# Mixing and spike stage: heads mixed inside the net's first matrix, spikes one round later, two norms written by ScalarE

## The edit

The stage is written out in full instead of looped. TensorE turns the heads of group g+1 ahead of block 4 of the first matrix and mixes them ahead of block 6; it turns x1 of group g+1, straight from `xs`, ahead of the last of the four tiles of the second matrix, whose first tile waits for each hidden block by itself. VectorE does the spikes of group g-1 after the norms of group g+1, and `y` has two buffers. The first norm is applied as subtract and multiply by gamma, then multiply by the root and add. The second and third norm are written by ScalarE, with a scale and a bias per row. Each norm has its own statistics and semaphores.

```diff
 def mix_and_spike(nc, io, mem, sem):
...
+        MIX_TURN, MIX = 4, 6
...
-        heads_out, x1 = sb("heads_out", [P, GT, D]), sb("x1", [P, GT, D])
-        y, count, rise, level = (sb(n, [P, GT, D]) for n in ("y", "count", "rise", "level"))
-        work = Names()
-        work.held = sem("c_held")
-        work.stats, work.moments = sb("c_stats", [P, GT, 6]), sb("c_moments", [P, GT, 2])
-        work.var, work.rstd = sb("c_var", [P, GT]), sb("c_rstd", [P, GT])
+        total, plain, heads_out = sb("total", [P, GT, D]), sb("plain", [P, GT, D]), sb("heads_out", [P, GT, D])
+        y, count, rise, level = sb("y", [P, 2, GT, D]), sb("count", [P, GT, D]), sb("rise", [P, GT, D]), sb("level", [P, GT, D])
+        stats, moments = sb("c_stats", [P, 3, GT, 6]), sb("c_moments", [P, 3, GT, 2])
+        var, rstd, moved = sb("c_var", [P, 3, GT]), sb("c_rstd", [P, 3, GT]), sb("c_moved", [P, 3, GT])
-        var_ready, rstd_ready = sem("c_var_ready"), sem("c_rstd_ready")
+        var_ready, rstd_ready = [sem(f"c_var_ready{i}") for i in range(3)], [sem(f"c_rstd_ready{i}") for i in range(3)]
+        FIRST, SECOND, THIRD = range(3)
+        xs_of = lambda g: mem.xs[:, GT * g:GT * g + GT, :]
...
         @block.gpsimd
         def _(pool):
-            def power(n):
-                pool.wait_ge(var_ready, n)
-                nc.gpsimd.tensor_tensor(work.rstd[:], work.var[:], mem.minus_half[:, 0:GT], ALU.pow).then_inc(rstd_ready, 1)
-            def sums(g, b, slot):
+            def power(which, g, applied):
+                pool.wait_ge(var_ready[which], g + 1)
+                wait(pool, applied, g)
+                nc.gpsimd.tensor_tensor(rstd[:, which], var[:, which], mem.minus_half[:, 0:GT], ALU.pow).then_inc(rstd_ready[which], 1)
+            def sums(g):
+                b, slot = g // (TPB // GT), g % (TPB // GT)
                 wait(pool, aT_ready, g)
                 nc.gpsimd.tensor_copy(heads_out[:, :, :].rearrange("p t (h d) -> p h t d", d=DK),
-                                      mem.attn[:, ds(HEADS * b, HEADS), ds(GT * slot, GT), :]).then_inc(heads_ready, 1)
+                                      mem.attn[:, HEADS * b:HEADS * b + HEADS, GT * slot:GT * slot + GT, :]).then_inc(heads_ready, 1)
                 wait(pool, x1_ready, g)
-                nc.gpsimd.tensor_tensor(total[:], mem.xs[:, ds(GT * g, GT), :], mem.enc[:, ds(GT * slot, GT), :], ALU.add).then_inc(sums_ready, 1)
-                nc.gpsimd.tensor_tensor(plain[:], mem.xs[:, ds(GT * g, GT), :],
-                                        beta[:, :].unsqueeze(1).to_broadcast([P, GT, D]), ALU.add).then_inc(sums_ready, 1)
+                nc.gpsimd.tensor_tensor(total[:], xs_of(g), mem.enc[:, GT * slot:GT * slot + GT, :], ALU.add).then_inc(sums_ready, 1)
+                nc.gpsimd.tensor_tensor(plain[:], xs_of(g), beta[:, :].unsqueeze(1).to_broadcast([P, GT, D]), ALU.add).then_inc(sums_ready, 1)
             pool.wait_ge(w_in, 3 * 16)
-            sums(0, 0, 0)
-            power(1)
-            power(2)
-            sums(1, 0, 1)
-            def round_of(g, more=True):
-                power(3 * g + 3)
-                power(3 * g + 4)
-                if more:
-                    sums(g + 2, (g + 2) // (TPB // GT), (g + 2) % (TPB // GT))
-                power(3 * g + 5)
-            run_rounds(pool, round_of, GROUPS - 2)
-            round_of(GROUPS - 2, False)
-            power(3 * GROUPS)
+            sums(0)
+            for g in range(-1, GROUPS - 1):
+                power(FIRST, g + 1, w_used)
+                power(SECOND, g + 1, x1_ready)
+                if g + 2 < GROUPS:
+                    sums(g + 2)
+                if g >= 1:
+                    power(THIRD, g - 1, x2_ready)
+            power(THIRD, GROUPS - 2, x2_ready)
+            power(THIRD, GROUPS - 1, x2_ready)
         @block.scalar
         def _(act):
+            a = nc.scalar.activation
             def copy_aT(g):
                 act.wait_ge(aT_ready, g + 1)
-                nc.scalar.activation(aT[:], turned[:], ACT.Copy).then_inc(aT_copied, 1)
+                a(aT[:], turned[:], ACT.Copy).then_inc(aT_copied, 1)
+            def copy_x1T(g):
+                act.wait_ge(x1T_ready, g + 1)
+                a(x1T[:], turned[:], ACT.Copy).then_inc(x1T_copied, 1)
             def net(g):
-                act.wait_ge(x1T_ready, g + 1)
-                nc.scalar.activation(x1T[:], turned[:], ACT.Copy).then_inc(x1T_copied, 1)
                 for m in range(KH + 1):
+                    if m == MIX_TURN and g + 1 < GROUPS:
+                        copy_aT(g + 1)
                     if m < KH:
                         act.wait_ge(f_ready, KH * g + m + 1)
                         if m == 0:
                             wait(act, y_ready, g)
-                        nc.scalar.activation(hT[:, m], filled[:, m % 2], ACT.Relu).then_inc(f_used, 1)
+                        a(hT[:, m], filled[:, m % 2], ACT.Relu).then_inc(f_used, 1)
                     if m:
                         act.wait_ge(f_used, KH * g + m)
-                        nc.scalar.activation(hT[:, m - 1], hT[:, m - 1], ACT.Square).then_inc(h_ready, 1)
-            def stage_x1(g):
-                act.wait_ge(x1_ready, g + 1)
-                wait(act, x1T_ready, g)
-                nc.scalar.activation(x1[:], mem.xs[:, ds(GT * g, GT), :], ACT.Copy).then_inc(x1_staged, 1)
+                        a(hT[:, m - 1], hT[:, m - 1], ACT.Square).then_inc(h_ready, 1)
+            def apply(which, g, src, known, done):
+                act.wait_ge(known, g + 1)
+                for t in range(GT):
+                    last = a(mem.xs[:, GT * g + t], src[:, t], ACT.Identity, bias=moved[:, which, t:t + 1], scale=rstd[:, which, t:t + 1])
+                last.then_inc(done, 1)
+            def apply_x1(g):
+                apply(SECOND, g, total, x1_moved, x1_ready)
+            def apply_x2(g):
+                act.wait_ge(x1T_ready, g + 1)
+                apply(THIRD, g, count, x2_moved, x2_ready)
             def copy_y(g):
                 act.wait_ge(y_ready, g + 1)
-                wait(act, x2_ready, g)
-                nc.scalar.activation(y[:], spikes[:].rearrange("p a (c d) -> p (a c) d", d=D), ACT.Copy).then_inc(y_copied, 1)
+                wait(act, x2_moved, g - 1)
+                a(y[:, g % 2], spikes[:].rearrange("p a (c d) -> p (a c) d", d=D), ACT.Copy).then_inc(y_copied, 1)
             copy_aT(0)
-            stage_x1(0)
-            def round_of(g):
+            apply_x1(0)
+            copy_x1T(0)
+            for g in range(GROUPS):
                 net(g)
-                copy_aT(g + 1)
-                stage_x1(g + 1)
+                if g >= 2:
+                    apply_x2(g - 2)
+                if g + 1 < GROUPS:
+                    apply_x1(g + 1)
+                    copy_x1T(g + 1)
                 copy_y(g)
-            run_rounds(act, round_of, GROUPS - 1)
-            net(GROUPS - 1)
-            copy_y(GROUPS - 1)
+            apply_x2(GROUPS - 2)
+            apply_x2(GROUPS - 1)
         @block.vector
         def _(dve):
             v = nc.vector
-            def wide(row):
-                return row[:, :].unsqueeze(1).to_broadcast([P, GT, D])
-            def norms(g, ch, n):
+            ch = Chain(dve, dve_s)
+            def measure(which, src, eps):
+                for t in range(GT):
+                    last = ch.mark(v.bn_stats(stats[:, which, t], src[:, t]))
+                dve.wait_ge(dve_s, last)
+                for t in range(GT):
+                    last = ch.mark(v.bn_aggr(moments[:, which, t], stats[:, which, t]))
+                dve.wait_ge(dve_s, last)
+                v.tensor_scalar(var[:, which], moments[:, which, :, 1], eps, None, ALU.add).then_inc(var_ready[which], 1)
+            def move(which, g, known):
+                dve.wait_ge(rstd_ready[which], g + 1)
+                v.scalar_tensor_tensor(moved[:, which], moments[:, which, :, 0], -1.0, rstd[:, which], ALU.mult, ALU.mult).then_inc(known, 1)
+            def norms(g, between=None):
                 dve.wait_ge(w_ready, g + 1)
                 dve.wait_ge(sums_ready, 2 * g + 2)
-                v.tensor_tensor(total[:], total[:], mixed[:].rearrange("p a (c d) -> p (a c) d", d=D), ALU.add).then_inc(w_used, 1)
+                ch.link(v.tensor_tensor(total[:], total[:], mixed[:].rearrange("p a (c d) -> p (a c) d", d=D), ALU.add))
+                if between is not None:
+                    move(THIRD, between, x2_moved)
+                measure(FIRST, total, scal[:, 0:1])
+                for t in range(GT):
+                    last = ch.mark(v.scalar_tensor_tensor(total[:, t], total[:, t], moments[:, FIRST, t, 0:1], gamma[:], ALU.subtract, ALU.mult))
+                dve.wait_ge(dve_s, last)
+                dve.wait_ge(rstd_ready[FIRST], g + 1)
+                for t in range(GT):
```

(94 more changed lines are left out.)

## The computation

```python
# layer 0, attention: x gets its position encoding first (x + pe), out are the heads' results
out = out @ Wo.T + bo
x = x + out
normalized = (x - mean) / jnp.sqrt(var + eps_rby)      # first norm
attn = normalized * gamma_rby + ln_beta
# second norm, then the net with spikes, then the third norm
x = _layernorm(x + attn)
h = jnp.square(jax.nn.relu(jnp.einsum('bsd,fd->bsf', x, W_fc)))   # 256 -> 1024
y = jnp.einsum('bsf,df->bsd', h, W_proj)                          # 1024 -> 256
def step(mem, _):
    reset = spike_fn(mem - THRESHOLD)
    mem_new = BETA * mem + y - reset * THRESHOLD
    return (mem_new, spike_fn(mem_new - THRESHOLD))
_, spks = jax.lax.scan(step, mem0, None, length=NUM_STEPS)        # 5 steps
x = _layernorm(x + jnp.sum(spks, axis=0) / NUM_STEPS)
# then layer 1: linear attention with a gated net, and a mixture of experts
```

## Where the time went without the edit

| | |
|---|---|
| time, median of 3 runs | 3672.88 us (3664.81 to 3682.27) |
| profiled execution | 3673.22 us, span 3671.2 us |
| busy over the whole span | TensorE 3373.9 us, VectorE 2264.2 us, ScalarE 1716.2 us, GpSimd 400.2 us |
| first matrix of the net, L858 | 256 matmuls, 122.9 us busy |
| second matrix, L866 | 512 matmuls, 111.9 us busy |
| ScalarE's wait for xs ahead of its copy of x1, L753 | 149.9 us in 8 waits |
| GpSimd's wait for the variances, L699 | 279.1 us in 24 waits |

### Profiler output for the unedited kernel

The page is one execution under the profiler, slowest core; times in us unless marked ns, Lnnn a source line. Parts: engine busy times, 40 slices in busy tenths (PEclk is TensorE's granted clock), DMA queues, the critical chain, the costliest instruction groups (busy, mean ns, idle before and its releaser), DMA issues. The chain is left out here.

```text
span 3671.2 us, 54014 instructions
## 1 busy us (share of the span) xinstructions
PE 3373.9 (92%) x20436; PEld 2174.8 (59%) x20437; DVE 2264.2 (62%) x2737; ACT 1716.2 (47%) x3176; POOL 400.2 (11%) x474
## 2 busy tenths in 40 slices
PE   6699999999999999977885899999999998699996
PEld 3333333333333333325554899999999998466665
DVE  4588888888888888715886434443344442444445
ACT  3267777777777777733331222222222322322224
POOL 1000000000000000002220111111111110144331
PEclk9789999999999999959997999999999997699998
DMA  4601112211111111020000000000000003411114
GB/s 145 150 14 27 27 27 34 32 27 27 27 27 27 27 27 27 1 80 7 0 0 24 1 0 0 0 0 0 0 0 0 0 0 108 156 44 44 46 46 146
DMA packets 68483, 126.22 MB, mean 34 GB/s; under 512 B 12545, under 2 KB 43393, under 8 KB 64897
## 3 DMA queue, kind: packets, MB, share of 16 engines
q1 hardware_dynamic: 61440, 105.58, 12.3%
q0 software_dynamic: 6912, 18.88, 1.7%
HBM read 89.56 MB, written 34.60 MB: 34 GB/s over the span
## 5 line engine op out<-in xcount | busy, mean ns | idle before, releaser
L511 DVE TENSOR_REDUCE top<-search 128x2 f32<-128x1024 f32 x1024 | 1207.7, 1221 | 161.0 <-PE search L550 156.8
L497 ACT ACTIVATE probs<-scoresT 128x512 f32<-128x512 f32 x2048 | 1064.8, 603 | 352.9 <-PE scoresT L561 350.8
L561 PE MATMUL scoresT<-qst,kst 49*128 49x512 f32 x2048 | 759.7, 456 | 27.4 <-ACT probs L497 8.8
L561 PEld LDWEIGHTS scoresT<-qst,kst 49*128 49x128 f32 x2048 | 345.0, 189 | 680.9 <-ACT probs L497 598.6
L550 PE MATMUL search<-kst,qst 48*128 48x512 f32 x2048 | 631.9, 450 | 40.4 <-DMA kst<-k_parts 20.2
L575 PE MATMUL outT<-probs,vstage 128*32 128x512 f32 x4096 | 562.3, 622 | 1.1
L550 PEld LDWEIGHTS search<-kst,qst 48*128 48x128 f32 x2048 | 282.3, 190 | 79.1 <-DVE top L511 36.3
L458 POOL COPY vstage<-values 128x272 f32<-128x272 f32 x32 | 13.5, 424 | 1417.1 <-PE outT L575 1319.3
L1103 DVE COPY attn<-B 128x1024 f32<-128x1024 f32 x32 | 39.2, 1225 | 207.8 <-PE B L1228 207.8
L575 PEld LDWEIGHTS outT<-probs,vstage 128*32 128x32 f32 x4096 | 82.5, 109 | 138.3 <-ACT probs L497 85.8
L1703 PE MATMUL m_first<-e_w,m_xT 128*128 x288 | 137.2, 599 | 0.3 <-issue 0.3
(11 more groups left out here) (284 smaller groups left out, 5249.1 us busy)
## 6 DMA issues: line engine op xcount, KB each, us to landing
kst<-k_parts SPq DMA_DIRECT2D x192, 128.0 KB, 5.0
qst<-q_parts SPq DMA_DIRECT2D x192, 64.0 KB, 4.2
e_w<-in_L_ffn_W SPq DMA_DIRECT2D x3, 4096.0 KB, 28.2
q_parts<-parts SPq DMA_DIRECT2D x16, 512.0 KB, 3.2
k_parts<-parts SPq DMA_DIRECT2D x16, 512.0 KB, 4.9
back<-y_rows SPq DMA_DIRECT2D x16, 512.0 KB, 8.8
xs<-in_L_attn_x SPq DMA_DIRECT2D x2, 2048.0 KB, 13.1
x_rows<-xs SPq DMA_DIRECT2D x1, 4096.0 KB, 14.6
```

Of the source, the lines that this page charges most:

```text
L497: nc.scalar.activation(probs[:, kt % RING, b], bank_of(("keys", s, QB * kt + b))[:], ACT.Exp).then_inc(p_ready, 1)
L511: v.reduce_max(both, bank_of(("search", s, i))[:], AX.X).then_inc(two_used, 1)
L561: nc.tensor.matmul(bank_of(what)[:], kst[HALF * g:HALF * g + STACK + 1, s % RING, P * kt:P * kt + P], qst[HALF * g:HALF * g + STACK + 1, s ...
```

## On the chip

The kernel now needs 1.0% less time.

The changed kernel took 3636.53 us (median of 4 runs, 3633.61 to 3638.36), the kernel before beside it 3675.14 us (4 runs, 3664.81 to 3682.27). The ratio is 0.9895, 95% interval 0.9876 to 0.9914: faster by 39 us. The profiled spans are 3636.6 and 3671.2 us.

The account below looks back on a forecast made before the run. The prediction took a serial chain to bound the rounds; falling from 40.0 to 34.2 us, seven rounds would save 41 us, less some 3 us given back at the end: 3636 us, range 3620 to 3658 us.

Parts of the forecast that it names:

- a serial chain: Rounds of the mixing and spike stage: bound by a serial chain rather than one engine, at 40.0 us a round.
- TensorE's 6.3 us of idle time: In a round before: 1.76 us waiting for aT, the rest for x1's write (1.94), staging copy (1.06) and x1T copy.
- Counted at 28.7 us into a round: Second matrix: x1 is there about 28.7 us into a round, before its turn at 29.3 us.
- 12.8 us from the end of the mix to x1: Norms to x1: norms take 9.3 us, the power and the move 1.5 us, ScalarE's write 2 us.
- 34.2 us and 41 us for seven: Rounds fall to TensorE's 33.8 us, say 34.2 us: 5.8 us saved in each of seven rounds, 41 us.
- VectorE keeps 31 to 33 us a round: VectorE, after handing ScalarE two writes (1.4 to 1.9 us each): about 29.5 us, or 31 to 33 with GpSimd's sums.
- hide the copy behind the last quarter of the second matrix: x1 is turned before the second matrix's last quarter, so its copy hides behind 3.5 us of matmuls.
- give back 3 us because two spike blocks stand in a row: End of the stage: the last two spike blocks stand in a row on VectorE, giving back some 3 us.
- the sum of 38 us: Whole kernel: 41 us from seven rounds, less some 3 us given back at the end; predicted 3636 us.
- the forecast way to a slower kernel: GpSimd's sums slow VectorE and written-out code's instruction loading stalls engines: rounds 42 us, kernel 3690 us; slower: 0.03.
- I had expected 1.5 to 3.5 us: VectorE per round: about 29.5 us, or 31 to 33 us with GpSimd's sums slowing it.

## Looking back

### Why the prediction was right, and where its terms were off

**The main cause.** The kernel became 39 us faster, and its stage 38.3 us shorter, because two changes of order together freed the rounds from VectorE's waits: the heads are mixed inside the first matrix, so that the norms can start while it runs, and the spikes come a round later, so that VectorE never waits for the net's result. A cycle of VectorE fell from 39.78 us (32.94 us busy) to 33.30 us (31.64 us busy). With these two changes of order, but VectorE writing the norms and x1 turned behind the second matrix, the kernel took 3645.55 us (0.992 of before), and the stage 336.0 us, against 369.4 us before and 331.1 us with everything. Smaller parts that no run undid are in those 33.4 us too: the written-out loop, ScalarE's copy of x1 left out, the first norm in two operations instead of three, and waits for single blocks.

Taking one of the two out of the changed kernel costs most of the gain: with the mix put back behind the first matrix the stage took 364.9 us (kernel 3671.3 us, 0.9996 of before), with the spikes put back into their own round 356.9 us (3664.15 us, 0.9967). Both runs kept the turn of x1 ahead of the last tile of the second matrix, which holds up that tile, and so the net's result, when x1 is late. By estimates from their rows, without this early turn the late spikes alone would make rounds of some 36.5 us and the early mix alone rounds of 37 to 39 us, against 40.0 us before and 33.5 us with both. That the changed kernel needs both is shown; that one alone would bring nothing is not.

**What bounds the rounds.** The prediction took a serial chain for the bound, rather than one engine, and went by TensorE's 6.3 us of idle time. The chain is right, but it was more exactly VectorE's own stream: the net's result was ready before VectorE was through with x1, so a round was VectorE's work plus its waits, three of 1.1 to 1.3 us for a power and one of 2.1 us for the result. TensorE's gaps were their shadow. With one of the two moves undone VectorE had a long wait again: 9.2 us a round for the result with the spikes in their own round, 4.7 us for the mix with the mix behind the first matrix.

**When x1 is there.** Counted at 28.7 us into a round, with its turn at 29.3 us; measured 28.86 and 28.92 us, with a wait of 0.33 us. The agreement is in part luck: the count had 12.8 us from the end of the mix to x1, and so the mix at 15.9 us into the round. The mix ended at 14.8 us, and x1 took 14.1 us from there, because VectorE was not free for another 0.7 us and the power and the small operation behind it took 2.5 us instead of 1.5 us.

**The size of a round.** Forecast 34.2 us and 41 us for seven; measured 33.5 us on average and 46.0 us. The term that was off is TensorE's round, taken as 33.8 us from its busy time in a round with gaps and raised to 34.2 us; without gaps it was 33.0 us.

**ScalarE's writes.** The prediction said that VectorE keeps 31 to 33 us a round beside TensorE's 33.8 us. It came to 31.64 us busy in a cycle of 33.30 us: VectorE is full as well. With both writes back on VectorE its cycle was 35.47 us, but the kernel took 3636.71 us, no different that can be measured, since VectorE starts ahead in a round without spikes, which left 8.5 us more in the rounds, and the end is shorter by 3.4 us and the start by 1.3 us. In eight groups that part of the change is worth 3.7 us of the stage.

**The place where x1 is turned.** It was to hide the copy behind the last quarter of the second matrix. Put back behind that matrix, rounds took 34.13 us: 0.8 us a round in the steady state, 7.4 us of the stage. The kernel took 3644.85 us, which its interval (0.9882 to 0.9938 of before) does not set apart from the changed kernel.

**The end of the stage.** Forecast to give back 3 us because two spike blocks stand in a row; it gave back 8.2 us. The row of two was sized about right: with a second buffer for the counts the last block still started 3.6 us after its input was there. What the prediction left out is the one buffer of counts. VectorE waits for ScalarE to read it, in part behind ScalarE's relus and squares of the last group; with the second buffer the end took 55.7 us instead of 63.3 us, 7.6 us less. It also left out that the last result comes 3.8 us earlier than before, since the second matrix starts 13.7 us after the first instead of 17.4 us, and 0.8 us that the last write lost on ScalarE.

So the sum of 38 us came out by luck, through two errors that cancelled: 5 us too little in the rounds, 5 us too little given back. Of the forecast way to a slower kernel, waits for the written-out code did not show: TensorE is busy 33.0 of 33.3 us in the steady rounds. GpSimd's sums did cost VectorE 4.2 us a round instead of 2.0 us, and its cycle still came to 33.30 us.

### What to carry to other kernels

Write down one round of the engine that never gets ahead: its busy time, each of its waits, and the work it could have done in each. If the round is that sum, a shorter instruction elsewhere brings nothing; putting older, ready work between a request and its answer does. Here two reorderings belonged together: the input had to come early and the other work had to be a round old, and with either undone VectorE waited again, 4.7 or 9.2 us a round. When one part of several is undone, look at what the parts that stay then do: the early turn of x1, which saves 0.8 us a round in the whole, held up the last tile of the second matrix in both of those kernels. Check the last rounds by themselves: a buffer that never delays the steady rounds can delay those where nothing else is left to do.

### What the runs showed of the hardware

GpSimd's sums stop VectorE's operations with two SBUF inputs almost entirely. In the changed kernel's timeline:

```profile
1760.84 2.42 POOL L711 TENSOR_TENSOR total<-xs,enc 128x1024 f32<-128x1024 f32 x1 [2.21 <-ACT xs L755]
1761.08 3.27 DVE L832 SCALAR_TENSOR_TENSOR count<-level,count 128x1024 f32<-128x1024 f32 x1
...
1763.22 3.33 POOL L712 TENSOR_TENSOR plain<-xs,beta 128x1024 f32<-128x1024 f32 x1
1764.27 3.37 DVE L833 SCALAR_TENSOR_TENSOR rise<-level,y 128x1024 f32<-128x1024 f32 x1
...
1767.67 1.23 DVE L834 SCALAR_TENSOR_TENSOR level<-level,rise 128x1024 f32<-128x1024 f32 x1
```

Undisturbed, these VectorE operations take 1.22 us. The first ends 1.09 us after GpSimd's first sum, the second 1.09 us after GpSimd's second, and that sum in turn takes 3.33 us where it took 2.33 to 2.40 us with VectorE idle: they go in turns rather than side by side. Two operations and 4.2 us of VectorE's cycle are lost so, against one operation and 2 us in the kernel before. I had expected 1.5 to 3.5 us. The Trainium skill, page "SBUF — State Buffer", section "Who interferes with whom", says that a VectorE instruction with two SBUF inputs contends with a GpSimd instruction that reads SBUF, and that this contention is an exclusive lock. The trace agrees: 3.27 us against 1.22 us.

TensorE's granted clock fell behind some of its waits. With the spikes in their own round, TensorE waited 4.37 us for x1; in the eight turns behind that wait, which took 1.97 us instead of 1.04 to 1.09 us, the granted clock was 0.50 (1.2 GHz, the lower of its two levels), and in the next 4.8 us of the round shown 0.68 on average. From the turn to the next first matrix that kernel took 5.75 to 7.03 us in the last six of its seven rounds, against 4.33 to 4.39 us in the changed kernel: 12 us in all. The length of the wait alone does not tell when the clock falls: with the mix behind the first matrix, of four waits of 3.07 us one was followed by a fall (0.65 over 4.85 us) and three by none; in the kernel before, the turns took 1.97 us behind 3.33 us of idle time and 1.09 us behind 3.32 us, where the clock fell only in the first matrix that followed (0.50). In that kernel two such falls made VectorE wait 0.74 and 1.95 us for the mix, so some 3 of the 46 us that the rounds gave are the clock's. In the changed kernel the granted clock was 1.00 from the second round to the first matrix of the last group.
